# Routing of a mixture of experts cut into five pieces, ranks accumulated in PSUM, the last pair's rounds in other banks

## The chip, the cores and the metric

The kernel runs on one core of a Trainium2 chip. The metric is the device time of one execution in microseconds (us), as the median of the runs shown. A profile shows one execution in detail; all rows below come from it. The engines are TensorE (PE, its weight loads PEld), VectorE (DVE), ScalarE (ACT), GpSimd (POOL) and SyncE (SP). Each executes its own instructions in the order in which they were written; between engines only semaphores set the order.

## The reference

What is computed, cut to what matters here: 16 images of 114 tokens (a class token, 36 patches, 77 text tokens), 192 channels, 12 heads, 8 experts of which each token takes two.

```python
h = concatenate([patch_embedding(x), txt], axis=1)
h = h + attention(layernorm(h))            # q, k, v with a gated low-rank part
h = h + ffn(layernorm(h))

def ffn(x):
    scores = sqrt(softplus(flat @ gate_w))
    _, indices = top_k(scores + gate_bias, 2)
    weights = take_along_axis(scores, indices, 1)
    weights = weights / clip(weights.sum(-1), 1e-6)
    y = expert(flat, w1s, w2s, w3s)        # the shared expert, every token
    ...                                    # routed: the two chosen experts, weighted
    return y + routed
```

## The kernel before

**Stages.** After the loads and the first embeddings come 16 steps, one for each image n: attention of image n, its second layer norm, and in between the shared expert of an earlier pair of images and the routing of an earlier group. Behind step 15 stands a passage that ends the last group's routing and the shared expert of the last two pairs (6 and 7). Then the routed stage: 36 tiles of 128 rows, sorted by expert in a buffer xs in HBM, go through their expert and are added to the output.

**A step.** Each engine has its own `step(n)`. TensorE: scores, values, transposes, parts of the shared expert (three halves of a round per step), transposes of the probabilities, `spread` (line 513, widens the reciprocal row sums), `weigh_v`, `qk` of image n + 1, `project`. ScalarE: exponentials and copies out of PSUM. VectorE (line 1250): `norm2` of image n - 1, two maxima, the copy of the logits, `norm1` of image n + 2, the two row sums of the probabilities (`sum_p`, line 1058, already on VectorE), `norm1_end`, `row_sums` (reciprocal and widening), `attend_end`, `k_bias` of image n + 1, `residual` with the statistics of the second norm. GpSimd (line 944): the reciprocal deviation `rstd_of` of both norms, the square root of one group's softplus, and the scatters of normalised rows to xs.

**The shared expert.** Pairs of images in three rounds; a round fills a gate bank and an up bank of PSUM (`up_banks`, banks 4 and 5, for one round of the last pair 2 and 3), VectorE clips and multiplies (`shared_clip`, `shared_gate`, `shared_product`), `shared_down` multiplies the hidden rows by the third matrix, `shared_sum` adds the result to the residual.

**Routing.** Images form five groups (`GROUPS`: images 0 to 3, 4 to 7, 8 to 10, 11 to 13, 14 and 15). With L the last image of a group: `absolute` in step L + 1; the softplus as a series on VectorE in step L + 2 (`softplus_a`, `softplus_b`), the square root on GpSimd behind it; in step L + 3 `first_choice` and `second_choice`, the sum of both masks (PICK), on TensorE `rank` (two products: how many earlier rows of the same image took the expert, and how many of the whole image), and `rank_copy`; in step L + 4 `place_rows`, which adds the running count `run` image by image, and `shares`, the weights. Almost every one of these instructions waits for the one before (`link`, line 1141). Groups 3 and 4 end in the passage.

**Scatters.** In each step of FIRST_SCATTERS GpSimd issues the first scatter of an image, waits until it has landed, copies the second weight into the row, and issues the second scatter. The next thing in its order is `rstd_of` of image n + 3's first norm. The last five images (TAIL) are scattered in the passage, behind `fill_out`, which counts eight DMAs of filler rows issued by SyncE.

**The passage.** VectorE's order is written out at lines 1343 to 1399: choices of group 3, the last norm, the rest of group 4, the tables that tell each tile its expert and row (lines 1374 to 1393), and then the products of pair 7. SyncE loads tails of weights, then rows, once the tables and all scatters are there (lines 358 to 367). TensorE waits for all sums before it touches the first tile (line 721).

## Time and profile before

| | us |
|---|---|
| median of three runs | 586.58 (585.66 to 586.84) |
| the profiled run | 584.4 |
| its span | 582.6 |
| TensorE busy | 522.9 (90%) |
| VectorE busy | 313.0 (54%) |
| ScalarE busy | 218.9 (38%) |
| GpSimd busy | 150.7 (26%) |

How to read it: the span is from the first to the last instruction, what lies around it makes the run's time. Busy shares are means over stages with different limits: in the routed stage TensorE is busy nearly throughout, in the steps four engines pass work around. A row of an engine's order of time gives the start, the time of the instruction, engine, line, operation, what is written and read, a count, and in brackets the idle time of the engine before it and what ended that. In such a row several instructions of the same line can be merged.

### The profile page before, as it was taken

To read this page: it belongs to the slowest core of one execution; us is meant where nothing else is said; L and a number is where in the kernel's file an instruction comes from. 1 tells how busy PE (TensorE), PEld (TensorE's weight loads), DVE (VectorE), ACT (ScalarE), POOL (GpSimd) and SP (SyncE) were. 2 spreads that over 40 slices of the span, in tenths; PEclk is the share of its full clock that TensorE was granted. 3 is DMA by queue.
4 is the path that set the end of the run, shared out by engine and by line. 5 is a ranking of instruction groups with operands and counts; after the bars stand their busy time and mean duration, and the time that the engine had idled before them with its cause. 6 is when DMAs were issued, how large, how long until landed. Compare 5 with 4: busy or idle time off the path is not lost.

```text
span 582.6 us, 11081 instructions
## 1 busy us (share of the span) xinstructions
PE 522.9 (90%) x3360; PEld 389.2 (67%) x3361; DVE 313.0 (54%) x957; ACT 218.9 (38%) x657; POOL 150.7 (26%) x188
## 2 busy tenths in 40 slices
PE   4898899898888989898687999999999999999993
PEld 3776687676676867676656677766666766666663
DVE  2466778778586788776771433333333333333331
ACT  1455454453344544244201433333333333333331
POOL 0111111411234225124670122222222222222222
PEclk9899999999898999898687999999999999999997
DMA  7602333333124010019423333334333333333421
GB/s 254 176 18 75 101 102 102 114 102 95 57 90 127 19 29 10 21 31 259 112 56 106 75 81 81 84 88 89 89 83 84 85 81 81 81 81 81 84 46 14
DMA packets 42294, 50.16 MB, mean 86 GB/s; under 512 B 5473, under 2 KB 33878, under 8 KB 42134
## 3 DMA queue, kind: packets, MB, share of 16 engines
q1 hardware_dynamic: 33404, 42.67, 25.1%
q0 software_dynamic: 7744, 6.40, 7.9%
q10 hardware_dynamic: 1114, 0.68, 0.4%
q8 instruction: 18, 0.29, 0.2%
q14 instruction: 14, 0.11, 0.1%
HBM read 35.85 MB, written 13.77 MB: 85 GB/s over the span
## 4 chain that ended last, share of the span: by engine, by line
PE 68%; DVE 17%; DMA 5%; issue 4%; POOL 3%; ACT 2%; SPq 1%; POOLq 0%; DVEq 0%; ACTq 0%
PE ps L673 16%; PE ps L696 13%; PE ps L681 9%; PE ps L687 4%; PE ps L560 4%; PE ps L547 3%; DVE psum_r L1060 3%; PE ps L461 3%; PE ps L551 3%; DMA xs<-rows,slot 2%; POOL rt L928 2%; PE ps L525 2%; PE ps L490 2%; ACT prob L805 1%; PE ps L509 1%
## 5 line engine op out<-in xcount | busy, mean ns | idle before, releaser
L1403 DVE TENSOR_SCALAR ubuf<-ps 128x384 f32<-128x384 f32 x72 | 39.9, 554 | 132.1 <-PE ps L681 132.1
L985 POOL DMA_INDIRECT acc<-yout,idx x36 | 56.5, 1569 | 195.5 <-DVE meta L1415 97.5
L673 PE MATMUL ps<-w,xT 128*128 x288 | 104.8, 487 | 0.9 <-ACT xT L892 0.9
L696 PEld LDWEIGHTS ps<-wdn,hTs 128*128 128x128 f32 x432 | 69.2, 190 | 20.0 <-issue 20.0
L696 PE MATMUL ps<-wdn,hTs 128*128 x432 | 79.8, 335 | 0.7 <-ACT hTs L886 0.7
L886 ACT COPY hTs<-ps 128x384 f32<-128x384 f32 x72 | 34.4, 479 | 110.3 <-PE ps L687 110.3
L673 PEld LDWEIGHTS ps<-w,xT 128*128 128x128 f32 x288 | 49.2, 190 | 20.5 <-issue 1.1
L681 PE MATMUL ps<-wtail,xT 64*128 64x384 f32 x288 | 56.2, 508 | 0.0
L805 ACT ACTIVATE prob<-ps,smx 114x114 f32<-114x114 f32 x192 | 50.5, 404 | 0.6 <-DVE smx L1055 0.6
L547 PE MATMUL ps<-x2p,wsh 128*128 128x228 f32 x192 | 48.2, 376 | 2.6 <-DVE ubuf L1118 2.6
L919 POOL TENSOR_TENSOR st<-st,cst 114x1 f32<-114x1 f32 x32 | 8.1, 253 | 158.4 <-DVE st L1094 98.1
L882 ACT ACTIVATE gbuf<-ps 128x384 f32<-128x384 f32 x72 | 35.4, 491 | 12.0 <-PE ps L681 7.2
L547 PEld LDWEIGHTS ps<-x2p,wsh 128*128 128x128 f32 x192 | 35.1, 199 | 4.6 <-issue 4.1
L681 PEld LDWEIGHTS ps<-wtail,xT 64*128 64x128 f32 x288 | 24.8, 186 | 16.8 <-issue 7.5
L551 PE MATMUL ps<-x2p,wst 64*128 64x228 f32 x192 | 32.9, 421 | 0.0
L1421 DVE TENSOR_SCALAR yout<-ps,meta 128x192 f32<-128x192 f32 x36 | 15.1, 418 | 29.5 <-PE ps L696 29.5
L979 POOL CAST idx<-meta 128x1 uint32 (+1 forms) x36 | 27.6, 768 | 12.1 <-DMA acc<-hsum 12.1
L820 ACT ACTIVATE gbuf<-ps 128x456 f32<-128x456 f32 x24 | 13.6, 568 | 44.0 <-PE ps L551 44.0
L1055 DVE TENSOR_REDUCE smx<-ps 114x6 f32<-114x684 f32 x32 | 26.3, 865 | 5.8 <-PE ps L481 5.7
L811 ACT COPY probT<-ps 114x684 f32<-114x684 f32 x32 | 25.0, 781 | 11.6 <-PE ps L497 11.5
L461 PE MATMUL ps<-xT,wa_sb 128*128 128x114 f32 x192 | 27.6, 298 | 0.5 <-ACT xT L783 0.5
L890 ACT COPY xT<-ps 128x128 f32<-128x128 f32 x36 | 9.6, 266 | 47.7 <-PE ps L667 47.7
(164 smaller groups left out, 877.8 us busy)
## 6 DMA issues: line engine op xcount, KB each, us to landing
wtail<-in_w SPq DMA_DIRECT2D x72, 192.0 KB
w<-in_w SPq DMA_DIRECT2D x16, 384.0 KB, 4.3
xs<-filler SPq DMA_DIRECT2D x8, 582.0 KB, 8.2
wdn<-in_w SPq DMA_DIRECT2D x8, 576.0 KB, 6.4
xin<-xs SPq DMA_DIRECT2D x36, 97.0 KB
w<-in_patches SPq DMA_DIRECT2D x1, 1332.0 KB, 11.0
acc<-hsum SPq DMA_DIRECT2D x12, 85.5 KB
h<-in_txt SPq DMA_DIRECT2D x15, 57.8 KB
```

The source lines that it names most:

```text
L461: last = mm(bank(b)[:, 0:N], wa_sb[:, c, col:col + P], xT1[n % 2][:, c, :], start=(c == 0), stop=(c == 1))
L547: mm(bank(up_banks(k)[up])[:, to], wsh[:, up * I + at:up * I + at + P], x2p[p % 2][:, 0, :], start=True, stop=False)
L551: last = mm(bank(up_banks(k)[up])[:, to], wst[part, at:at + P], x2p[p % 2][part, 1, :], start=False, stop=True)
L673: mm(ps[:, 2 * up + half, 0:HALF], xT[s][:, 0, :], w13[:, e, at:at + HALF], start=True, stop=False)
L681: mm(ps[:, 2 * up + half, 0:HALF], xT[s][part, 1, :], wtail[s][part, half * HALF:(half + 1) * HALF], start=False, stop=True).then_inc(done, 1)
L696: last = mm(ps[:, 6, 0:D], hT[half][:, k, :], wdn[:, e, kk * D:(kk + 1) * D], start=(kk == 0), stop=(kk == I // P - 1))
L805: last = nc.scalar.activation(prob[0:N, a * N:(a + 1) * N], bank(a // 3)[0:N, (a % 3) * N:(a % 3 + 1) * N], ACT.Exp, bias=smx[n % 2][:, a: ...
L882: nc.scalar.activation(gbuf[half][:, 0:HALF], ps[:, half, 0:HALF], ACT.Silu).then_inc(silu_done, 1)
L886: cp(hT[half][:, :, :].rearrange("p k n -> p (k n)"), ps[:, 4 + half, 0:HALF]).then_inc(rhT_done, 1)
L979: pool.tensor_copy(idx[s][:, :], meta[:, bass.ds(t, 1), ID]).then_inc(idx_done, 1)
L985: pool.indirect_dma_start(acc[:, :], bass.IndirectOffsetOnAxis(idx[s][:, 0:1], 0), yout[s][:, :], None, compute_op=ALU.add).then_inc(y_out ...
L1403: V.tensor_scalar(ubuf[half][:, 0:HALF], ps[:, 2 + half, 0:HALF], -LIMIT, LIMIT, ALU.max, ALU.min)\
```

## The change

It does the following.

- The softplus is cut at another place (`softplus_a` has 9 of its 15 instructions). Its halves, the first choice, the second choice with placing, and the shares are five pieces with a table of steps each: `SOFT_A`, `SOFT_B`, `FIRST_CHOICE`, `SECOND_CHOICE`, `SHARES`. Group 0's softplus is in steps 5 and 6, its choices in 7 and 8, placing and shares in 8. Some pieces stand early in VectorE's step (behind the maxima), some late (before `attend_end`); `place_rows` stands between `attend_end` and `k_bias`.
- Ranks: VectorE makes prefix sums of the masks over the images of a group with two shifted additions in a buffer `before`; TensorE accumulates within-image rank and prefix in one PSUM region and the group's total in another; `place_rows` reads both from PSUM in two instructions instead of one copy and two per image. Products and casts that existed for each of the two choices become one each.
- `row_sums` moves ahead of the shared product and of `norm1_end`.
- GpSimd: the square root is in the step of `SOFT_B`, ahead of `rstd_of` of the second norm as before; the second scatters stand at the head of the next step, which is the same order; first scatters start a step later and go two or three at a time at the end; in step 15 the first scatters come before the square root and the deviation.
- Passage: pair 7's rounds 0 and 2 use banks 2 and 3; round 0 goes before pair 6's last matmuls; pair 7's last matmuls go round by round into banks 1 and 6; `shared_sum` of pair 6 moves behind the tables; the square root of group 4 goes behind the first two tail images; the loads of the second tile's weight tails go behind those of the first rows; TensorE waits for two sums fewer before the first transposes.

```diff
+SOFT_A = {5: 0, 9: 1, 12: 2, 15: 3}
+SOFT_B = {6: 0, 10: 1, 13: 2, 15: 3}
+FIRST_CHOICE = {7: 0, 11: 1, 14: 2}
+SECOND_CHOICE = {8: 0, 12: 1, 14: 2}
+SHARES = {8: 0, 13: 1, 14: 2}
+FIRST_SCATTERS = {8: (0,), 9: (1,), 10: (2,), 11: (3,), 13: (4, 5), 14: (6, 7), 15: (8, 9, 10)}
...
 def up_banks(k):
-    return (2, 3) if k == ROUNDS * (PAIRS - 1) + 1 else (4, 5)
+    return (2, 3) if k in (ROUNDS * (PAIRS - 1), ROUNDS * (PAIRS - 1) + 2) else (4, 5)
+def out_at(p, m):
+    if p == PAIRS - 1:
+        return bank(6 if m else 1)[0:N, 0:D]
+    return bank(7)[0:N, m * D:(m + 1) * D]
...
 load_tails(0, 0)
-load_tails(1, 1)
 ...
 load_rows(0, 0)
 load_rows(1, 1)
+load_tails(1, 1)
...
 def scores(n):
+    if ranked[0]:
+        pe.wait_ge(rank_read, ranked[0])
...
 def rank(g):
     pe.wait_ge(picks, g + 1)
+    mm(ranks, cst[0:N, C_TRI:C_TRI + N], before[:, 0, 2 * E:2 * E + w], start=True, stop=False)
+    mm(ranks, cst[0:N, C_ONE:C_ONE + N], before[:, 2, 0:w], start=False, stop=True)
+    mm(total, cst[0:N, C_ONE:C_ONE + N], before[:, 2, w:w + E], start=True, stop=True).then_inc(rank_ps, 1)
...
 # TensorE's step: spread(n), then
-if n - 3 in LAST_OF:
-    rank(LAST_OF[n - 3])
+if n in SECOND_CHOICE:
+    rank(SECOND_CHOICE[n])
...
 # TensorE, passage
+pe.wait_ge(pT_done, 2 * B)
+pe.wait_ge(oT_done, B)
 rank(last - 1)
+shared_in(z, 0, 0)
+shared_in(z, 0, 1)
 for m in range(2):
     shared_down(z - 1, m)
-shared_in(z, 0, 0)
-shared_in(z, 0, 1)
...
+pe.wait_ge(logit_done, B)
+for r in range(ROUNDS):
+    pe.wait_ge(hh_done, ROUNDS * z + r + 1)
+    for m in range(2):
+        for k in range(2):
+            kk = 2 * r + k
+            done = mm(out_at(z, m), hidden_of(z, r)[:, k, m * N:(m + 1) * N], wdns[:, kk * D:(kk + 1) * D], ...)
...
 # GpSimd
 def step(n):
+    seconds(n - 1)
     if n + 2 < B:
         rstd_of(n + 2, mv1, 8, rstd1)
+    if n == B - 1:
+        firsts(n)
+    if n in SOFT_B:
+        square_root(SOFT_B[n])
     rstd_of(n, mv2, 12, rstd2)
+    if n < B - 1:
+        firsts(n)
...
+seconds(B - 1)
 pool.wait_ge(fill_out, 16 * E)
+tail(0)
+tail(1)
+square_root(len(GROUPS) - 1)
+for k in range(2, TAIL):
+    tail(k)
...
 # VectorE
 def place_rows(g):
+    dve.wait_ge(rank_ps, g + 1)
+    V.tensor_tensor(rv(g, RANK), ranks..., run[:, g, :]..., ALU.add)
+    V.tensor_tensor(run[:, g + 1, :], run[:, g, :], total, ALU.add).then_inc(rank_read, 1)
+    dve.wait_ge(rank_read, g + 1)
+    link(V.tensor_tensor(rt[:, W0:W0 + 2, 0:w * E], rt[:, M1:M1 + 2, 0:w * E], twice(g, RANK), ALU.mult))
     link(V.tensor_reduce(rs[:, 6:8, 0:w], both(W0, g), AX.X, ALU.add))
+    V.tensor_copy(slot[:, :, first:first + w], rs[:, 6:8, 0:w]).then_inc(slots, 1)
...
 # VectorE's passage, in its new order
 first_choice(last - 1); norm2(B - 1); second_choice(last - 1)
 logit_copy(B - 1, ...); absolute(last)
+place_rows(last - 1); shares(last - 1); shared_clip(z - 1, 2)
 softplus_a(last); softplus_b(last)
 shared_gate(z - 1, 2); shared_product(z - 1, 2, ...)
+shared_clip(z, 0); shared_product(z, 0, SILU_LIMIT)
 first_choice(last); second_choice(last); shares(last); place_rows(last)
 ...   # tables
+shared_sum(z - 1, 0.5)
 for r in (1, 2): shared_clip(z, r); shared_product(z, r, SILU_LIMIT)
```

## Rows read from the trace of the kernel before

**Rows 1.** The page: TensorE's granted clock in 40 slices, tenths of full.
```profile
PEclk9899999999898999898687999999999999999997
```

**Rows 2.** VectorE's order of time: the statistics of the residual, steps 3, 4, 5, 14, 15.
```profile
75.05 0.36 DVE L1091 BATCH_NORM_STATS2 st<-hsum 114x6 f32<-114x192 f32 x1
...
89.13 0.36 DVE L1091 BATCH_NORM_STATS2 st<-hsum 114x6 f32<-114x192 f32 x1
...
104.81 0.36 DVE L1091 BATCH_NORM_STATS2 st<-hsum 114x6 f32<-114x192 f32 x1
...
259.35 0.36 DVE L1091 BATCH_NORM_STATS2 st<-hsum 114x6 f32<-114x192 f32 x1
...
273.93 0.36 DVE L1091 BATCH_NORM_STATS2 st<-hsum 114x6 f32<-114x192 f32 x1
```

**Rows 3.** TensorE's order of time, step 5: the two instructions that had to wait.
```profile
100.16 0.39 PE L518 MATMUL ps<-cst,r_wide 114*128 114x114 f32 x2 [0.52 <-DVE r_wide L1074]
...
103.48 0.91 PE L525 MATMUL ps<-ow_sb,oT 128*114 128x192 f32 x4 [0.68 <-DVE oT L1081]
```

**Rows 4.** GpSimd's order of time: a square root and scatters, steps 5 to 15.
```profile
103.20 5.43 POOL L928 TENSOR_TENSOR rt<-rt,cst 114x32 f32<-114x32 f32 x1 [6.10 <-DVE rt L1184]
...
159.70 1.17 POOL L932 DMA_INDIRECT xs<-rows,slot  x1 [0.30 <-issue]
165.77 0.18 POOL L957 COPY rows<-w2nd 114x1 f32<-114x1 f32 x1 [4.90 <-DMA xs<-rows,slot]
...
261.53 1.17 POOL L932 DMA_INDIRECT xs<-rows,slot  x1 [0.28 <-issue]
263.00 1.12 POOL L932 DMA_INDIRECT xs<-rows,slot  x1 [0.30 <-issue]
270.81 0.30 POOL L957 COPY rows<-w2nd 114x1 f32<-114x1 f32 x2 [6.69 <-DMA xs<-rows,slot]
```

**Rows 5.** VectorE's order of time: waits for GpSimd, steps 6, 8 and 9.
```profile
109.44 0.60 DVE L1099 TENSOR_SCALAR rows<-hsum,st 114x192 f32<-114x192 f32 x2 [2.46 <-POOL st L922]
...
151.10 0.38 DVE L1021 TENSOR_SCALAR xh<-h,st 114x192 f32<-114x192 f32 x1 [2.79 <-POOL st L922]
...
168.31 0.38 DVE L1021 TENSOR_SCALAR xh<-h,st 114x192 f32<-114x192 f32 x1 [0.72 <-POOL st L922]
```

**Rows 6.** VectorE's order of time: the softplus series; first and last of placing and shares.
```profile
101.12 1.33 DVE L1175 SCALAR_TENSOR_TENSOR rt<-rt 114x32 f32<-114x32 f32 x6
...
133.52 0.16 DVE L1234 TENSOR_TENSOR rt<-rt,run 114x8 f32<-114x8 f32 x1
...
137.37 0.15 DVE L1220 TENSOR_TENSOR w2nd<-rs 114x4 f32<-114x4 f32 x1
```

**Rows 7.** The chain that ended last, in order of time (start, us, what), the passage.
```profile
276.08 4.37 issue
...
284.18 6.92 PE ps L560 x24
...
316.82 2.84 PE ps L673 x8
```

**Rows 8.** Busy time by windows: length, five engines with counts, clock, DMA share, GB/s.
```profile
276.00:280.00 4.00, 0.08 (x2) 0.00 (x0) 1.64 (x9) 0.55 (x1) 3.62 (x4) 0.93 1.11 252
...
284.00:288.00 4.00, 3.82 (x12) 3.76 (x13) 3.42 (x20) 1.65 (x3) 2.55 (x4) 0.50 0.08 23
```

**Rows 9.** VectorE's order of time, step 4: the idle before the logits.
```profile
81.29 0.17 DVE L1107 COPY lg<-ps 114x8 f32<-114x8 f32 x1 [1.45 <-PE ps L445]
```

**Rows 10.** VectorE's order of time, passage: group 3's first choice, the tables' end.
```profile
278.12 0.18 DVE L1198 TENSOR_TENSOR rt<-rt,cst 114x24 f32<-114x24 f32 x1 [3.54 <-POOL rt L928]
...
304.47 0.17 DVE L1393 CAST etab<-tv 1x37 int32<-1x37 f32 x1
```

**Rows 11.** SyncE's order of time, passage: tails of weights, then the first rows.
```profile
305.78 4.26 SPq L355 DMA_DIRECT2D wtail<-in_w  x4
310.96 5.55 SPq L345 DMA_DIRECT2D xin<-xs  x3
```

More of the change, by code:

```diff
@@ L973, in _ @@
                 scatter_second(n, second[:, k, :])
+            rstd_of(0, mv1, 8, rstd1)
+            rstd_of(1, mv1, 8, rstd1)
+            for n in range(B):
+                step(n)
+            seconds(B - 1)
+            pool.wait_ge(fill_out, 16 * E)
+            tail(0)
[3 more added lines that the diff above has]
+                tail(k)
             def add_rows(t, s):
@@ L1009, in _ @@
                 V.memset(xh[s][:, D:2 * P], 0.0).then_inc(ones_done, 1)
+            V.memset(before[:, :, :], 0.0).then_inc(ones_done, 1)
             dve.wait_ge(pos_in, 32)
@@ L1164, in absolute, with series @@
                 V.scalar_tensor_tensor(part(g, TMP), logit(g), -1.0, logit(g), ALU.mult, ALU.max).then_inc(absl, 1)
+            def series(g, odds):
+                for c in odds:
+                    link(V.scalar_tensor_tensor(part(g, Q), part(g, Q), 1.0 / c, part(g, Z2), ALU.add, ALU.mult))
             def softplus_a(g):
@@ L1171, in softplus_a @@
                 link(V.tensor_tensor(part(g, Z), part(g, Z), part(g, U), ALU.mult))
-            def series(g, odds):
-                for c in odds:
-                    link(V.scalar_tensor_tensor(part(g, Q), part(g, Q), 1.0 / c, part(g, Z2), ALU.add, ALU.mult))
-            def softplus_b(g):
                 link(V.tensor_tensor(part(g, Z2), part(g, Z), part(g, Z), ALU.mult))
@@ L1316, in step @@
                     embedded(4)
+                if n == 14:
+                    shares(SHARES[n])
             dve.wait_ge(pos_done, 1)
@@ L1372, in then @@
                 dve.wait_ge(tstep, ends[0])
-            then(V.tensor_tensor(off[:, 0, :], run[:, :], cst[0:N, C_REG:C_REG + E], ALU.subtract))
+            then(V.tensor_tensor(off[:, 0, :], run[:, last + 1, :], cst[0:N, C_REG:C_REG + E], ALU.subtract))
             jc = jcmp[:, 0:E * MOST].rearrange("p (e j) -> p e j", e=E)
```

181 lines of the change are left out of this document (87 added, 94 removed).

## The prediction

> **What bounds the kernel now.** I read four views in this order. First the page's slices [rows 1]: TensorE's clock reads 9 from the 23rd slice to the last but one, the routed stage, which the change leaves alone; the dips lie in the sixteen steps and the passage behind them, and there the change works.
>
> Next VectorE's order of time, by the one instruction that each step has near its end, the statistics of the residual (line 1091); call its start in step n T(n). Step 4, even and without routing, takes 14.08 us (75.05 to 89.13), step 5, with a softplus, 15.68, step 15 14.58. The eleven steps 5 to 15 take 184.80 together, 89.13 to 273.93 [rows 2]. In TensorE's order of time no instruction of step 4 has an idle before it, so 14.08 is its own work. In step 5 it waits 0.52 for the widened row sums and 0.68 for the attention output [rows 3]; without them an odd step is 14.48. Eleven steps free of routing would be 5 x 14.08 + 5 x 14.48 + 14.58 = 157.4, so **routing costs 27.4 us** in them. That is what can be won there.
>
> Third, who waits for whom. GpSimd's square root of one group takes 5.43 [rows 4]. It starts when the softplus ends, late in step 5, and stands ahead of the reciprocal deviation of the step's second norm, so VectorE waits 2.46 for that [rows 5]. Then the scatters: GpSimd issues a first scatter at 159.70, does nothing until it has landed, at 165.77 (6.07) [rows 4], and only then copies a weight, issues the second scatter and makes the deviation that VectorE takes up at 168.31, 2.54 later. In step 8 such a wait held VectorE 2.79 [rows 5], and the widening of the row sums stood behind it. Last, plain instructions: a chained one of the series costs 1.33/6 = 0.22, and the 21 of placing and shares run from 133.52 to 137.52, 4.0 in one piece on the way to the attention output [rows 6].
>
> Fourth, the chain of waits behind step 15: TensorE idles 4.37, 24 matmuls take 6.92, and the first routed matmul starts at 316.82, T(15) + 42.9 [rows 7]. The granted clock reads 0.93 in 276 to 280 and 0.50, the 1.2 GHz level, in 284 to 288 [rows 8].
>
> **The change, steps 5 to 15.** Its instructions are priced at 0.22 chained and 0.2 otherwise [rows 6]. Placing with the rank copy falls, for a group of four, from 14 instructions to 7, counting the two prefix adds; shares from 8 to 7; over five groups 32 fewer, some 6.5 us of VectorE. The products that treat both choices at once have twice the columns; no row has one, it lies between one and two of the old, 0.22 to 0.44, and I take 0.22, the nearer by its single start (at 0.44 all ten add 2.2, most of it covered). The memset lies in the start, where VectorE waits for inputs: nothing, 0.2 uncovered.
>
> The widening moves ahead of the shared product and the norm's end. In odd steps that makes it about 0.8 earlier, and a late deviation no longer holds TensorE's spread and weighing. So steps 5 and 7, with 9 and 7 late instructions (2.0 and 1.6), come out at their bare 14.48. Steps 6 and 10 have six early instructions (1.3), which fit into the 1.45 that VectorE idles there before the logits [rows 9]. The square roots of steps 6 and 13 now start in mid-step and end before the second norm wants GpSimd.
>
> What is late next, step by step:
> - Step 8: the second choice, 8 instructions, 1.75, exceeds the 1.45 by 0.3; the rank's third product adds about 0.2 on TensorE: 0.5. Placing, 5 instructions, 1.1, waits for the rank between attention output and key bias; behind it stand key bias and residual, and behind these TensorE's next scores. TensorE's shared block covers the key bias; the residual comes 1.1 late.
> - Step 9: GpSimd issues the scatter of image 0 at T(8) + 2.2 (as 261.53 against 259.35 [rows 2, 4]), so the deviation is there at 2.2 + 6.07 + 2.54 = 10.8. Norm's end, shared sum and output are 1.25, nine instructions 2.0: 14.05, plus the 1.1. TensorE is ready for it at 13.15 (102.80 - 89.13 - 0.52 [rows 2, 3]): 2.0. Bounds: 0 with a landing that is covered, 5.2 with 9.28, from 261.53 to 270.81, two scatters beside the fills [rows 4].
> - Step 10's square root comes behind the second scatter of image 1: it starts near T(9) + 10.8 and ends at 16.2, so the norm in step 11 is 1.05 late: 0.75 there (0 to 4).
> - Step 12: as 8, with nine late instructions for seven: 0.8. Step 13: residual 0.5, six early instructions without an idle 0.5, seven late 0.45: 1.45.
> - Step 14: both choices, and TensorE's rank waits for the second, 1.75 behind the widening; weighing, next projection and output queue behind that wait: 1.4. Step 15: the shares at the end of 14 delay the norm: 0.4.
>
> Sum 0.5 + 2.0 + 0.75 + 0.8 + 1.45 + 1.4 + 0.4 = 7.3, so the steps give 27.4 - 7.3 = **20.1**. The scores' new wait for the read of the rank costs nothing: the key bias they also need comes later on VectorE.
>
> **The passage.** GpSimd issues three first scatters ahead of the fourth square root, 1.47 each by 261.53 and 263.00 [rows 4]. The root, at T(15) + 4.2 before (278.12), comes 4.0 later, counting a step 15 that is 0.4 longer. From root to tables it took 304.64 - 278.12 = 26.5 [rows 10]. There the chain loses instructions, but the fifth root stands behind four scatters, pair 6's last product behind a softplus, and the last rank behind 24 matmuls: by the same walk 27.5 with TensorE at full clock, 29.7 at the low level; I take +2.0. From tables to the first routed matmul it took 12.2 [rows 7, 10], the 24 matmuls whole behind the last product. Now a third of them is, 6.92/3 = 2.3, so -4.6; pair 6's sum, moved ahead of the products, gives 0.8 back: -3.8. SyncE has a floor beside it: tail loads took 4.26 ahead of the rows [rows 11]; one half is moved behind them, so the rows go out at tables + 1.14 + 2.13 + 0.92 = 4.2, and landing and turning, at most 5.86 (310.96 to 316.82), I take 3.9: 8.1, below the 8.4 of the other way. The moved loads are wanted in the second tile only, behind a whole first one. Together 4.0 + 2.0 - 3.8 = **+2.2** (-2 to +5). The rounds' other banks save a wait that VectorE covers here: nothing, 1 at most.
>
> TensorE idles about 8 us behind step 15 instead of 4.37, and the clock fell after that idle [rows 7, 8]. The Trainium skill, "TensorE: Matmul & The Clock Gate", section "What's actually happening", calls the throttled state the default, which activity releases; by it the longer idle makes a cold passage likelier, and the time that of rival 1.
>
> **Sum.** 20.1 - 2.2 = 17.9. The profiled run took 584.4, its span 582.6; the median of the three runs is 586.58, 0.4% above. The saving is taken off the median: 586.6 - 17.9 = **568.7**.
>
> **Rivals.**
> 1. Cold passage: TensorE keeps 1.2 GHz from step 15 to the routed stage. For it: the longer idle and 0.50 [rows 8]. Against: slice 21 reads 8, so it was back at full in between [rows 1]. Price: half of 6.92 for pair 6, as much for the last rounds, less the part already taken, about 6: 575.
> 2. All covered: leftovers hidden, passage even: 586.6 - 27.4 = 559. For it: TensorE goes by its own work in step 4. Against: step 9's chain of 10.8 is measured.
> 3. **Slower.** The landings become the clock of steps 9 to 12 and of the passage, since each deviation or root stands behind one. Each us over 6.07 then costs one in all five. At 17.9 / 5 + 6.07 = 9.7 us of mean landing the gain is gone; at 11 it is 568.7 + 5 x 4.9 - 1.5 = 592. For it: 9.28 with two in flight beside the fills. Against: 6.07 for one [rows 4]. The Trainium skill, "DMA: Bandwidth & Descriptors", section "Queues, rings and completion order", has an engine alternate between queues packet by packet, so a scatter shares with the fills and needn't outwait them; two landed by 270.81 while the DMA share was still 1.11 at 276 to 280 [rows 4, 8], which agrees.
> 4. The change doesn't do what it says: root and deviation still meet on GpSimd for every group, as in step 10: three stalls of 2.46 and what follows each, about 9: 578; with part of rival 3, no change.
>
> **Chances.** Forecast (562 to 573) 0.58; rivals 1 and 4, up to 585, 0.21; rival 2 0.11; within 0.2%, about what a measurement of this kernel can tell from no change, 0.03; rival 3 0.07. Faster 0.90, same 0.03, slower 0.07. Range: landings of 9.28 twice (6.4), placing uncovered three times (3.3) and the passage at +5 (2.8) give 581; the floor with the passage at -2 gives 557. Cut by a little at both ends, 559 to 580 leaves out 0.17.
>
> **What would show it.** Right: eleven steps in about 165; VectorE's waits of 2.46 and 2.79 gone or under 1.1; a wait of TensorE near 1 ahead of step 14's rank; a wait of VectorE of about 7 for the fourth root; first routed matmul near T(15) + 45; pair 7's last matmuls in thirds. Wrong: step 9 or 10 over 17.5, landings over 9, the clock at 0.50 through the whole passage, or odd steps over 15.5 that wait for nothing named here.

## The result, and the profile after it

The changed kernel takes 571.95 us (median of four runs, 571.62 to 574.10), the kernel before 586.71 beside it (585.66 to 587.16): a ratio of 0.976, 95% interval 0.973 to 0.979, 14.8 us less. The forecast was 568.7. The profiled execution took 572.19, its span 570.3.

The page of the changed kernel shows where the dips of TensorE's clock are now, as [rows 1] did for before (tenths of full speed in 40 slices of the span):

```profile
span 570.3 us, 11066 instructions
...
PEclk9898989999989999996887999999999999999998
```

The deepest slice, 6, is now the 19th, 257 to 271, right behind step 15; the 8 of the 12th slice is steps 9 and 10.

VectorE's order of time, the statistics of the residual at T(4), T(8), T(9), T(10) and T(15), the same rows as [rows 2] (start, length, engine, line, operation):

```profile
91.60 0.36 DVE L1133 BATCH_NORM_STATS2 st<-hsum 114x6 f32<-114x192 f32 x1
...
150.04 0.36 DVE L1133 BATCH_NORM_STATS2 st<-hsum 114x6 f32<-114x192 f32 x1
166.65 0.36 DVE L1133 BATCH_NORM_STATS2 st<-hsum 114x6 f32<-114x192 f32 x1
182.19 0.36 DVE L1133 BATCH_NORM_STATS2 st<-hsum 114x6 f32<-114x192 f32 x1
...
257.50 0.36 DVE L1133 BATCH_NORM_STATS2 st<-hsum 114x6 f32<-114x192 f32 x1
```

The eleven steps 5 to 15 take 257.50 - 91.60 = 165.90 for 184.80: **18.90 us saved**. From T(15) to the first routed matmul (302.44) it takes 44.94 for 42.89: 2.05 given back. From there to the end of the span it takes 267.86 for 265.78: 2.08 more. Together -14.77. That the medians differ by as much is chance: the three stretches are read from one execution of each kernel, and the experiments show that they scatter. The two profiled spans lie only 12.3 apart, because steps 0 to 4, whose code is nearly the same, took 2.47 longer in this execution (T(4) at 91.60 for 89.13); more of that at the end.

Step by step, T(n) - T(n-1) in us; "forecast" is the prediction's bare step (14.08, 14.48 or 14.58) with its leftover:

| step | 5 | 6 | 7 | 8 | 9 | 10 | 11 | 12 | 13 | 14 | 15 | sum |
|---|---|---|---|---|---|---|---|---|---|---|---|---|
| before | 15.68 | 17.79 | 16.62 | 18.30 | 16.50 | 19.45 | 16.68 | 15.08 | 18.50 | 15.62 | 14.58 | 184.80 |
| forecast | 14.48 | 14.08 | 14.48 | 14.58 | 16.48 | 14.08 | 15.23 | 14.88 | 15.93 | 15.48 | 14.98 | 164.7 |
| after | 15.00 | 14.07 | 14.39 | 14.98 | 16.61 | 15.54 | 14.54 | 15.63 | 14.39 | 15.13 | 15.62 | 165.90 |

What is left stands in steps 9 and 10, and the forecast named the place. GpSimd issues the scatter of image 0 and then waits for its landing (first two rows), so the deviation is late for VectorE (third), and TensorE waits for the attention output (fourth); in step 10 the same with image 1, and behind it the square root (fifth and sixth), which makes the second norm late in step 11 (last). The number in brackets is the idle time ahead and what ended it:

```profile
152.39 1.38 POOL L957 DMA_INDIRECT xs<-rows,slot  x1 [0.47 <-issue]
158.99 0.18 POOL L980 COPY rows<-w2nd 114x1 f32<-114x1 f32 x1 [5.22 <-DMA xs<-rows,slot]
...
161.87 0.38 DVE L1063 TENSOR_SCALAR xh<-h,st 114x192 f32<-114x192 f32 x1 [1.93 <-POOL st L947]
...
165.31 0.91 PE L537 MATMUL ps<-ow_sb,oT 128*114 128x192 f32 x4 [2.57 <-DVE oT L1123]
...
175.95 0.18 POOL L980 COPY rows<-w2nd 114x1 f32<-114x1 f32 x1 [6.28 <-DMA xs<-rows,slot]
...
178.42 5.43 POOL L953 TENSOR_TENSOR rt<-rt,cst 114x32 f32<-114x32 f32 x1
...
184.66 0.60 DVE L1141 TENSOR_SCALAR rows<-hsum,st 114x192 f32<-114x192 f32 x2 [1.26 <-POOL st L947]
```

Beside that wait of 2.57 the clock falls, by windows of TensorE (length, busy, count, granted clock, DMA share, GB/s), so step 10 pays too in this execution (in three others it kept its clock, see the experiments):

```profile
164.00:168.00 4.00, 2.69 (x12) 0.80 0.02 5
168.00:172.00 4.00, 4.00 (x32) 0.77 0.90 295
```

VectorE waits 6.54 for the fourth square root, T(15) + 7.19 where before has T(15) + 4.19 [rows 10]:

```profile
264.69 0.18 DVE L1241 TENSOR_TENSOR rt<-rt,cst 114x24 f32<-114x24 f32 x1 [6.54 <-POOL rt L953]
```

The passage, as the chain that ended last has it (start, us, what); it answers [rows 7]. First the idle of TensorE behind step 15, then the end: two of GpSimd's last four scatters, the landing of the last, SyncE's load of the rows, and the first routed matmuls:

```profile
259.18 7.73 issue
...
288.97 1.39 POOL xs L961
...
290.66 1.12 POOL xs L957
...
292.08 5.00 DMA xs<-second,slot
...
297.89 2.88 DMA xin<-xs
300.90 0.45 PE ps L689
...
302.44 3.56 PE ps L696 x5
```

In before the 24 last matmuls stood in this place, and the routed stage began at full clock [rows 7]. Now the scatters and their landing stand there. TensorE has nothing to do for 3.71 us ahead of 300.90, and the windows behind it show the first routed tile at the 1.2 GHz level:

```profile
298.00:302.00 4.00, 0.66 (x2) 0.69 0.37 96
302.00:306.00 4.00, 3.56 (x6) 0.50 0.42 121
```

### The profile page after: what moved, and what is told of

Its sections match the earlier page's. It is cut to its first block, busy times and chain, and to the rows that moved or that the text cites. A ratio compares the mean times of both kernels' runs of the same rounds, so it can differ in the third digit from the quotient of the medians.

```text
span 570.3 us, 11066 instructions
## 1 busy us (share of the span) xinstructions
PE 521.0 (91%) x3370; PEld 385.2 (68%) x3371; DVE 309.1 (54%) x926; ACT 218.1 (38%) x657; POOL 151.2 (27%) x188
## 4 chain that ended last, share of the span: by engine, by line
PE 70%; DVE 14%; DMA 5%; issue 5%; POOL 3%; ACT 2%; SPq 1%; POOLq 0%; DVEq 0%; ACTq 0%
PE ps L696 17%; PE ps L719 13%; PE ps L704 9%; PE ps L710 4%; PE ps L562 4%; PE ps L566 3%; PE ps L471 2%; PE ps L575 2%; DVE psum_r L1102 2%; PE ps L537 2%; ACT prob L830 2%; PE ps L509 2%; PE ps L502 1%; PE ps L521 1%; DMA xs<-rows,slot 1%
## 5 line engine op out<-in xcount | busy, mean ns | idle before, releaser
L696 PE MATMUL ps<-w,xT 128*128 x288 | 106.7, 494 | 0.9 <-ACT xT L917 0.9
L562 PE MATMUL ps<-x2p,wsh 128*128 128x228 f32 x192 | 49.9, 386 | 0.0
L836 ACT COPY probT<-ps 114x684 f32<-114x684 f32 x32 | 25.1, 785 | 12.2 <-PE ps L509 12.1
L509 PE MATMUL ps<-cst,prob 114*114 114x114 f32 x192 | 25.6, 270 | 2.2 <-ACT prob L830 2.2
```

Source lines behind the costliest of these rows:

```text
L509: last = nc.tensor.transpose(bank(a // 3)[0:N, (a % 3) * N:(a % 3 + 1) * N], prob[0:N, a * N:(a + 1) * N], ident[0:N, 0:N])
L562: mm(bank(up_banks(k)[up])[:, to], wsh[:, up * I + at:up * I + at + P], x2p[p % 2][:, 0, :], start=True, stop=False)
L696: mm(ps[:, 2 * up + half, 0:HALF], xT[s][:, 0, :], w13[:, e, at:at + HALF], start=True, stop=False)
```

## The experiments

Each kernel ran six times with the kernel before beside it. T(15) to the first routed matmul is called F; "routed" is the rest of the span. Sum, F and routed leave out what happens in steps 0 to 4, which the ratios contain, but they come from one profile each.

| kernel | ratio to before, 95% | median us | steps 5 to 15 | F | routed |
|---|---|---|---|---|---|
| before | 1 | 586.71 | 184.80 | 42.89 | 265.78 |
| after | 0.976 (0.973 to 0.979) | 571.95 | 165.90 | 44.94 | 267.86 |
| 1 root in its old step | 0.983 (0.978 to 0.988) | 578.50 | 171.59 | 47.06 | 268.43 |
| 2 widening late | 0.984 (0.979 to 0.989) | 578.29 | 170.71 | 46.03 | 268.13 |
| 3 second scatters late, 9 to 14 | 0.976 (0.971 to 0.981) | 573.46 | 161.59 | 51.00 | 268.30 |
| 4 fifth root earlier | 0.973 (0.968 to 0.978) | 571.24 | 163.76 | 47.76 | 267.36 |
| 5 filler behind step 15 | 0.975 (0.970 to 0.979) | 572.08 | 164.35 | 47.86 | 267.19 |
| 6 second scatters late, 9 to 12 | 0.969 (0.963 to 0.975) | 568.50 | 162.54 | 46.34 | 269.44 |
| 7 last products whole | 0.970 (0.965 to 0.976) | 570.14 | 164.95 | 45.88 | 265.78 |
| 8 old ranks and shares | 0.985 (0.978 to 0.991) | 576.76 | 169.57 | 47.56 | 268.12 |
| 9 = 6 + filler before rows | 0.968 (0.965 to 0.972) | 570.10 | 161.72 | 48.84 | 265.82 |
| 10 = 9 + rank between halves, fifth root earlier | 0.963 (0.959 to 0.966) | 565.33 | 162.31 | 44.79 | 265.83 |
| 11 = 10 + fourth root first, fifth before all tails | 0.957 (0.954 to 0.960) | 561.13 | 162.31 | 41.79 | 265.90 |
| 12 = 6 + widening late | 0.969 (0.964 to 0.974) | 570.44 | 162.98 | 44.62 | 267.58 |

The kernel before had medians of 587.9 to 589.8 beside them, so the ratios are better compared than the times.

How far one profile can be trusted shows where the code is the same. After and kernels 4, 5 and 7 have the same code up to step 14. Steps 5 to 8 and 12 to 14 agree within 0.02 us each, but steps 9 to 11 take 46.69 together in after and 45.28, 45.79 and 45.98 in the others. In the others TensorE waits 1.60 to 1.72 in step 9, not 2.57, and its clock stays full there (the window in kernel 4):

```profile
164.00:168.00 4.00, 4.00 (x37) 1.00 0.79 238
```

Step 15 took 14.90 to 15.62 in these four. After and kernels 1, 2, 6 and 12 have the same passage, and F lies between 44.62 and 47.06. A single difference within these spreads shows nothing by itself; how far before scatters is not known, since it has one profile.

**1. The cut of the softplus undone.** Theory: the gain comes from taking GpSimd's square root out of the second norm's way. Rival: the root was covered, fewer instructions and the widening made the gain.

```diff
-SOFT_B = {6: 0, 10: 1, 13: 2, 15: 3}
+SOFT_B = {5: 0, 9: 1, 12: 2, 15: 3}
 (softplus_a: 3 instructions, early in 5, 9, 12; softplus_b: 12, late in the same step)
```

> The changed kernel with one part undone: for the first three groups the softplus is no longer cut, but has its old division (four instructions early in steps 5, 9 and 12, the twelve others late in the same step), and GpSimd's square root stands again ahead of that step's second deviation. Theory (the gain comes from taking the square root out of the second norm's way): VectorE waits about 2.5 us for the second norm in steps 6, 10 and 13, and these three steps are 2 to 3.5 us longer each, 6 to 9 in all: 578 to 581. Rival (the gain comes from the fewer instructions and the earlier widening, the root was covered): waits under 1, sum of steps 5 to 15 within 1.5 of the changed kernel's 165.9, 571 to 573.5.

In the edit three instructions stand early, not four.

Measured: the steps take 5.7 more; the ratio is 0.007 higher, some 4 us, with intervals that just touch. GpSimd's and VectorE's rows of the first group, and VectorE's of the second:

```profile
104.62 5.43 POOL L953 TENSOR_TENSOR rt<-rt,cst 114x32 f32<-114x32 f32 x1 [6.23 <-DVE rt L1226]
...
110.87 0.60 DVE L1141 TENSOR_SCALAR rows<-hsum,st 114x192 f32<-114x192 f32 x2 [2.46 <-POOL st L947]
...
174.97 0.60 DVE L1141 TENSOR_SCALAR rows<-hsum,st 114x192 f32<-114x192 f32 x2 [2.46 <-POOL st L947]
```

The wait of [rows 5] is back to the hundredth, and steps 5 and 6 take 5.0 more. But the second group costs only 0.8 to 2.2 (steps 9 to 11, against the four profiles with the same code; the root leaves step 10's scatter wait and goes into step 9), the third 0.5 (12 and 13; no wait over 0.71 there). So the cut is worth 6.4 to 7.8 us in steps 5 to 14, most of it in group 0. Step 13, 18.50 in before, takes 13.70 here, so its gain is not the cut's. In before TensorE waited 1.70 in it for the widening, which stood behind the second choice, and its clock then read 0.58 (238 to 242); here, as in after, that choice is in step 14. No run puts the choice back, so this is read from the rows.

**2. The widening back at its old place.** Theory: it holds TensorE's spread in each odd step, and in step 9 the whole late deviation.

```diff
                 sum_p(n, 1)
-                row_sums(n)
 ...
                     norm1_end(n + 2)
+                row_sums(n)
```

> The changed kernel with the widening of the row sums back at its old place, behind the shared product and the end of the norm. Theory (the widening holds TensorE's spread and weighing, 0.5 to 0.8 us in each odd step and the whole wait where a deviation is late): steps 5, 7, 11, 13 are about 0.6 longer, step 9 about 2 longer, because the wait of 1.93 for the deviation then stands ahead of the widening: sum of the steps 168.5 to 171, time 574.5 to 577. Rival (TensorE waits there for the scores' softmax anyway): under 1 in all, 572 to 573.

Measured: 4.8 more in the steps, and all of it in steps 9 (17.66) and 10 (19.39); steps 5, 7 and 13 take 14.87, 14.33 and 14.62, within 0.25 of after. Steps 9 to 11 take 4.9 to 6.3 more than in the four profiles with the same code. The deviation is late as before, and now the widening and TensorE stand behind it, in step 10 first on VectorE, then on TensorE:

```profile
178.90 0.38 DVE L1063 TENSOR_SCALAR xh<-h,st 114x192 f32<-114x192 f32 x1 [2.94 <-POOL st L947]
...
179.96 0.61 PE L530 MATMUL ps<-cst,r_wide 114*128 114x114 f32 x2 [2.54 <-DVE r_wide L1116]
```

Step 9 has the same pair with 1.93 and 2.12. Behind the wait of 2.54 the clock read 0.50 (180 to 184). The part of the theory on the odd steps is refuted; the part on late deviations stands. Kernel 12 tests that further.

**3. Second scatters late in steps 9 to 14.** Theory: the landing of a first scatter is what holds steps 9 to 11. Rival: the nine late instructions of the softplus.

```diff
 def step(n):
-    seconds(n - 1)
+    if n == B - 1: seconds(n - 1)
     (deviation of norm 1, root, deviation of norm 2)
+    if n < B - 1: seconds(n - 1)
     if n < B - 1: firsts(n)
```

> The changed kernel with one thing more: in steps 9 to 14 GpSimd takes up the second scatter (the wait for the landing of the first, the copy of the weight, the issue) behind both deviations and the square root of the step, not ahead of them. Theory (a landing of 6.6 to 7.5 us holds the deviation of the first norm in step 9 and, through the square root of step 10, the second norm of step 11): the waits of 1.93, 0.59 and 1.26 go, step 9 falls from 16.6 to 14.6 to 15.2, and with the clock dip behind TensorE's wait of 2.57 the steps 9 to 11 are 3 to 5 us shorter: 567 to 569. Rival (step 9 is long because of its nine late instructions of the softplus): TensorE's wait of 2.57 for the attention output stays over 1.5, the steps are under 1 shorter: 571 to 572.

Measured: steps 9, 10 and 11 take 14.59, 14.07 and 14.45, 3.6 less than in after and 2.2 to 2.9 less than in kernels 4, 5 and 7. TensorE's wait in step 9 is 0.55. The rival is out: all its late instructions are still there. But the time is no better, since F grew from 44.94 to 51.00. GpSimd's rows at the head of step 15, and its fourth square root:

```profile
245.42 1.11 POOL L957 DMA_INDIRECT xs<-rows,slot  x1 [0.30 <-issue]
253.92 0.30 POOL L980 COPY rows<-w2nd 114x1 f32<-114x1 f32 x2 [7.38 <-DMA xs<-rows,slot]
...
261.24 4.21 POOL L953 TENSOR_TENSOR rt<-rt,cst 114x24 f32<-114x24 f32 x1
```

The late seconds of step 14 pushed the firsts of images 6 and 7 back; they landed beside the filler DMAs, 8.5 us after the second was issued, and the root stood behind: T(15) + 7.6 for + 2.9. The gain of the steps was lost in the passage.

**6. The same in steps 9 to 12 only.**

```diff
+    if n > 12: seconds(n - 1)
     (deviation of norm 1, root, deviation of norm 2)
+    if n <= 12: seconds(n - 1)
```

> The changed kernel with GpSimd's second scatters behind the deviations in steps 9 to 12 only; in steps 13 to 15 they stand as in the changed kernel. In the run in which they were late in steps 9 to 14, the steps 5 to 15 took 161.6 for 165.9, but GpSimd waited until 253.9 for the landing of images 6 and 7, 7.4 us into step 15's work, and the fourth root started at T(15) + 7.6 for + 2.9. Theory (that loss is of steps 13 and 14, where the first scatters are issued 2.8 later and land beside the fills): steps 9 to 11 stay at 14 to 14.6, the fourth root starts at T(15) + 3 to 4.5, the first routed matmul at T(15) + 45 to 47.5: 568 to 570. Rival (the fills and the scatters beside them take their time from when they are issued, and a shorter stretch of steps only meets them earlier): the fourth root still starts over T(15) + 6, 571 to 574.

Measured: steps 9 to 11 as in kernel 3, the root at 253.20 = T(15) + 2.6, F 46.34, 568.50. The theory holds. Its interval touches that of after, so the time alone doesn't separate the two; the steps do.

**12. Kernel 6 with the widening late.**

> The kernel with the second scatters late in steps 9 to 12, and the widening of the row sums back at its old place in all steps. With the widening late and the scatters early, step 9 took 17.66 and step 10 19.39, while the odd steps 5, 7 and 13 stayed where they were. Theory (the earlier widening is worth nothing by itself: it only keeps TensorE from standing behind a deviation that is late, and with the second scatters late none is): step 9 at 14.5 to 15, step 10 at 14.0 to 14.5, sum of the steps 5 to 15 within 1 of 162.5 (161.6 to 162.5 with the early widening), 567 to 570. Rival (the earlier widening shortens steps of its own accord, steps 9 to 11 above all, where the softplus and the scatters stand): sum of the steps 164.5 to 167, 570.5 to 573.

Measured: step 9 takes 14.60, step 10 14.07, the sum 162.98 for 162.54; the median, 570.44, lies 0.4 over the upper end of what was expected. In the steps the theory holds; without step 15, which scatters, the sums are 146.49 and 146.75. The earlier widening is worth 4.9 to 6.3 us beside late deviations and nothing without them. It is a shield, not a saving.

**8. Old ranks and shares at the new places.** Theory: the instructions cost their 0.2 each. Rival: VectorE has room for them.

```diff
-    mm(ranks, TRI, picks, start=True, stop=False)
-    mm(ranks, ONE, prefix, start=False, stop=True)
-    mm(total, ONE, prefix of the last)
+    mm(first half, TRI, picks); mm(second half, ONE, picks)
 (place_rows: copy out of PSUM, then two sums per image; two products, two casts; shares: two products)
```

> The changed kernel with the placing and the shares of before at the new places in the steps: ranks copied out of PSUM and summed image by image on VectorE (14 instructions for a group of four in the place of 5 and two prefix sums), two products in the place of one, two copies of slots. Theory (instructions on the way to the attention output and behind it cost their 0.2 us each): steps 8, 12 and 14 are 1 to 2 longer each, steps 9, 13 and 15 up to 0.8 longer, sum of the steps 169 to 172, and the passage 1 to 2.5 longer, for the two placings in it: 575.5 to 579. Rival (VectorE has room for them, the gain came from the order alone): sum of the steps within 1.5 of 165.9, 571.5 to 573.5.

Measured: 3.7 more in the steps (step 8 16.89 for 14.98, step 12 17.33 for 15.63, step 14 16.15, step 15 16.41), 576.76. Steps 9 and 10 are shorter, 15.32 and 14.26, against the expectation; image 0's scatter landed after 5.17 here, and TensorE waited 1.37. F is 2.6 more than in after, but only 0.5 over the longest F of the same passage, so a price in the passage is not shown. VectorE's rows of the placing in step 8, the copy out of PSUM and the last of 13 behind it, with the key bias that had to wait:

```profile
144.61 0.21 DVE L1274 COPY rt<-ps 114x64 f32<-114x64 f32 x1
...
147.25 0.16 DVE L1285 CAST slot<-rs 114x4 uint32<-114x4 f32 x1
147.44 0.95 DVE L1083 SCALAR_TENSOR_TENSOR kT<-ps,bqk_sb 64x228 f32<-64x228 f32 x2
```

Fourteen instructions in 2.8 us, 0.20 each, on the way to the residual. In the steps the theory holds.

**4. Fifth root earlier.** Theory: the passage is bound by GpSimd's series of roots and scatters. Rival: by TensorE's own work.

```diff
 tail(0)
-tail(1)
 square_root(last group)
-for k in range(2, TAIL): tail(k)
+for k in range(1, TAIL): tail(k)
```

> The changed kernel with GpSimd's fifth square root behind the two scatters of image 11, not behind the four of images 11 and 12. Theory (the passage is bound by GpSimd: root, slots of the last group, then four scatters one after the other, then their landing): the fifth root starts about 2.5 us earlier (276 for 278.55), the tables come 2.5 earlier, the last scatter is issued 2 to 2.8 earlier, and the first routed matmul comes at T(15) + 42 to 43 for 44.9; time 568.5 to 570 (567 if the first tile then runs at full clock). Rival (TensorE's own work behind step 15, from 266.91 on, sets the first routed matmul): T(15) + 44.3 to 45, 571.5 to 572.5.

Measured: the root starts 1.6 earlier against T(15), yet F is 47.76, longer than either theory gave. TensorE's and VectorE's rows:

```profile
273.56 7.15 PE L575 MATMUL ps<-wdns,hTs 128*114 128x192 f32 x24 [2.80 <-DVE hTs L1169]
...
284.36 0.17 DVE L1275 TENSOR_TENSOR rt<-ps,run 114x16 f32<-114x16 f32 x1 [4.34 <-PE ps L549]
```

VectorE now waits 4.34 for the last rank, which stands behind pair 6's 24 matmuls, and these took 7.15 at the low level, where after's took 4.16. As these rows read, neither engine alone is the bound: which of them is depends on TensorE's clock. The time gives no verdict, since the interval of the ratio reaches into that of after.

**5. Filler in the idle behind step 15.** Theory: keep TensorE busy there, and the clock and the passage hold.

```diff
+for k in range(24): mm(bank(2)[:, 0:N2], wdns[:, 0:P], wsh[:, 0:N2])
 pe.wait_ge(h2_done, B)
```

> The changed kernel with 24 more matmuls whose result nobody reads (128x228, into a bank that is free by then) ahead of TensorE's wait behind step 15, where it idles 7.73 us in the trace. Theory (the length of the passage hangs on TensorE's clock: 24 matmuls of pair 6 take 4.16 at full clock, 5.84 or 7.15 where the clock still reads 0.50, and the last rank stands behind them): the granted clock reads 0.9 to 1.0 from T(15) + 12 on, pair 6 takes 4.2, the first routed matmul comes at T(15) + 43.5 to 45, as the best passage so far or better, and the runs lie closer together: 569.5 to 571.5. Rival (the passage is bound by GpSimd's series of roots and scatters whatever the clock): T(15) + 44.9 to 48 as in the other traces, 571.5 to 574.

Measured: F 47.86 and 572.08, no gain. TensorE's filler and pair 6; then its clock by windows. A matmul in the program leaves two records, so the filler has 48; the 24 of pair 6, here and in the prediction, are records of 12:

```profile
256.81 9.99 PE L661 MATMUL ps<-wsh,wdns 128*128 128x228 f32 x48
...
275.76 7.07 PE L575 MATMUL ps<-wdns,hTs 128*114 128x192 f32 x24 [4.15 <-DVE hTs L1172]
```

```profile
260.00:264.00 4.00, 4.00 (x23) 1.00 0.53 142
...
272.00:276.00 4.00, 0.23 (x1) 0.86 0.17 45
276.00:280.00 4.00, 4.00 (x13) 0.50 0.18 49
```

The filler did bring the clock from 0.77 in 256 to 260 to full from 260 on (first row). The Trainium skill, "TensorE: Matmul & The Clock Gate", section "What's actually happening", has activity release the throttled state, and this row agrees. But TensorE then finished its two rounds sooner, waited 4.15 for VectorE's last product, and the clock fell there. The theory fails: the full clock was not kept over that idle.

**7. Last products whole.** The prediction gave the thirds 4.6 us.

```diff
+pe.wait_ge(hh_done, all rounds)
 for r in range(ROUNDS):
-    pe.wait_ge(hh_done, ROUNDS * z + r + 1)
```

> The changed kernel with one part undone: pair 7's 24 last matmuls stand whole behind its last product, not a third behind each product. The prediction gave that part 4.6 us. Theory from the trace (the rows of the first tile come at 300.9, bound by the four last scatters and their landing, 3.7 after TensorE was done): the matmuls run from about 295 to 300 to 302, and the first routed matmul moves by 0 to 1.5: 572 to 573.5. Rival (the term of the prediction): the first routed matmul 4 to 4.6 later, 576 to 577.

Measured: F 0.94 longer, but the routed stage 2.08 shorter, 570.14, below what either theory gave: nothing lost, and F + routed, 311.66, is below all five kernels with after's passage (312.20 to 315.78). The matmuls run up to the rows (first fence), and the first tile finds a full clock (the window behind 302):

```profile
295.00 7.06 PE L682 MATMUL ps<-wdns,prob 128*114 128x192 f32 x24 [5.22 <-DVE prob L1170]
```

```profile
302.00:306.00 4.00, 2.25 (x9) 1.00 0.54 163
```

**9. Filler before the rows, on kernel 6.** Theory: the idle ahead of the first routed tile is what makes the routed stage longer.

```diff
 done.then_inc(y_ps, 1)
+for k in range(16): mm(bank(5)[:, 0:N2], wdns[:, 0:P], wsh[:, 0:N2])
```

> The kernel with the second scatters late in steps 9 to 12, and behind TensorE's last products 16 matmuls more whose result nobody reads (128x228), to fill the 3.7 to 5 us in which TensorE waits for the rows of the first tile. Theory (the idle ahead of the first routed tile takes the clock to 0.50, and the first tile pays for it: the routed stage took 265.8 where the last products reached up to the rows, 267.4 to 269.4 where TensorE idled): granted clock 1.00 in the 8 us behind the first routed matmul, routed stage 265.5 to 266.5, first routed matmul not moved by more than 0.5; 565.5 to 567 for 568.5. Rival (the first tile is slow because of its own loads): routed stage 267.4 to 269.4, 568 to 569.

Measured: routed 265.82 for 269.44, so the mechanism holds. The time does not follow: 570.10 is above what either theory gave, and the first routed matmul came 2.5 later (F 48.84 for 46.34). The filler took 6.74, more than the idle that it was to fill, and ended some 2.9 behind the rows, which VectorE's first use of them puts at 298.62:

```profile
294.75 6.74 PE L686 MATMUL ps<-wsh,wdns 128*128 128x228 f32 x32
...
302.58 2.84 PE L698 MATMUL ps<-w,xT 128*128 x8 [0.88 <-ACT xT L919]
```

**10 and 11. The passage in another order.** Kernel 10 puts the last rank between the two halves of pair 6's matmuls and the fifth root behind the first tail; kernel 11 also puts the fourth root and the deviation ahead of the three first scatters, as before had it, and the fifth root ahead of all tails.

```diff
 10: shared_down(z - 1, 0)
+    shared_in(z, 1, 0); shared_in(z, 1, 1); rank(last)
     shared_down(z - 1, 1)
     GpSimd, passage: tail(0)
-    tail(1)
     square_root(last group)
+    tail(1)
 11: step 15: seconds(14)
-    firsts(15)
     square_root(3); deviation
+    firsts(15)
     passage:
-    tail(0)
     square_root(last group)
+    tail(0)
```

> The kernel before in this list with two edits of the passage: GpSimd's fifth square root behind the scatters of image 11 alone, and TensorE's last rank between the two halves of pair 6's 24 matmuls, not behind both. Theory (the path to the rows is the fifth root, the second choice, the last rank, the slots, four scatters, their landing; the earlier root alone brought nothing because VectorE then waited 4.3 us for a rank behind 24 matmuls at the low clock): the fifth root starts at T(15) + 18 to 18.5 for + 20.75, VectorE's wait for the last rank falls under 1, the last slots come 3 to 4 earlier than T(15) + 30.7, the first routed matmul comes at T(15) + 42.5 to 44: 562.5 to 565. Rival (TensorE's serial work is the bound: 24 matmuls at the low clock, pair 7's three rounds, its products): under 1 earlier, 565 to 567.

> The kernel before in this list with GpSimd's order at the end of before: in step 15 the fourth square root and the second deviation stand ahead of the first scatters of images 8 to 10, and the fifth root ahead of all scatters of the last groups. The prediction gave the three scatters ahead of the fourth root 4.0 us of the passage. Theory of the prediction: VectorE's wait of 6 to 7 for the fourth root falls under 3, first choice and second norm 3.5 to 4.3 earlier, and so the first routed matmul 2 to 4 earlier, T(15) + 39 to 42: 559.5 to 562. Rival (GpSimd's issues are one series of 1.4 us each, and what is put behind the root is only missing later: from T(15) to the last scatter it has 13 scatters, two roots and a wait for a landing): the fifth root comes 2 earlier but the last scatters are issued at the same time, within 1 of the run before.

Measured: kernel 10 565.33, F 44.79, both just over what its theory gave; the slots come at T(15) + 28.5 for + 30.7 in kernel 6, 2.2 and not 3 to 4 earlier, and VectorE's wait for the last rank is still 2.16 and not under 1. Kernel 11 **561.13**, F 41.79, 3.0 shorter than kernel 10. In kernel 11 GpSimd's fourth and fifth roots and its last scatter, VectorE's first choice, and the end of the passage on TensorE:

```profile
250.31 4.21 POOL L955 TENSOR_TENSOR rt<-rt,cst 114x24 f32<-114x24 f32 x1
...
254.56 0.18 DVE L1241 TENSOR_TENSOR rt<-rt,cst 114x24 f32<-114x24 f32 x1 [2.30 <-POOL rt L955]
...
266.52 3.43 POOL L955 TENSOR_TENSOR rt<-rt,cst 114x16 f32<-114x16 f32 x1
...
283.04 1.18 POOL L963 DMA_INDIRECT xs<-second,slot  x1 [0.30 <-issue]
...
293.40 2.84 PE L698 MATMUL ps<-w,xT 128*128 x8 [0.88 <-ACT xT L919]
```

VectorE's first choice comes at T(15) + 2.95 for + 6.62 in kernel 10 and + 7.19 in after: the 4 us that the prediction put on the three scatters ahead of the root are there, nearly whole. How the 3.0 us of F divide between the fourth root and the fifth, which both moved, was not tried. The rival of kernel 11, that GpSimd's series only moves its work, is out: the last scatter is issued 2.7 earlier against T(15). Kernel 11 is the fastest seen, 2.0% under the changed kernel by the two ratios, whose intervals lie apart.

## Why the prediction was right or wrong

**The size of the total.** Forecast -17.9, measured -14.8. In the two profiles the steps gave 18.90 for 20.1, the passage cost 2.05 for 2.2, and the routed stage cost 2.08 that the sum didn't have. That last term, the one that the sum put at nothing, is most of what is missing. The other two scatter: over the profiles with the same code the steps gave 18.9 to 21.0 and the passage cost 1.7 to 4.2.

**The bound.** Read rightly: the waits of TensorE for the row sums and the attention output, and behind them GpSimd. In the eleven steps TensorE's waits for these two were 9.1 + 7.9 = 17.0 us in before; after, by who waits for whom (total, times, longest), one of the two lines is left, that of the attention output:

```profile
PE ps L537 <- DVE oT L1123: 5.4, 3, 2.6
```

Kernels 1, 2 and 8 each undo one part, and cost 5.7, 4.8 and 3.7 against after in the steps, 14.2 of 18.9 if they add up; the new places of choices and scatters were not undone by a run. Of the signs, VectorE's wait for the fourth root came, 6.54 for about 7; its other waits are not all under 1.1: 1.93 is left in step 9 and 1.26 in step 11.

**The step in which a root meets the second norm.** Right in group 0 (5.0 us, kernel 1); steps in which nothing meets came out at 14.07 to 14.54, about the prediction's bare steps. For groups 1 and 2, of which rival 4 counted a stall of 2.46 each and more, kernel 1 shows only 0.8 to 2.2 and 0.5. By the rows the gain there came with the new places of the scatters and the choices (step 13: the second choice ahead of the widening) more than with the cut.

**The widening.** The prediction said that in odd steps it comes 0.8 earlier and so brings steps 5 and 7 to 14.48. They came out at 15.00 and 14.39, and kernel 2 shows that the widening has no part in it. What it does is the other half of the sentence: a late deviation no longer holds the spread, 4.9 to 6.3 us.

**The landing of a scatter, steps 9 to 11.** The chain of step 9 was right in its place and nearly in its size: the landing took 6.60 for 6.07, TensorE's wait 2.57 for 2.0, the step 16.61 for 16.48. In after the clock fell beside this wait: step 10 lost 1.46, forecast nothing, while the square root behind the second scatter, 0.75 in step 11, cost 0.06 there. In kernels 4, 5 and 7 the clock held, step 10 lost 0.34 to 1.08, and step 11 took 15.10, 0.62 over the bare step, near the forecast. Steps 9 to 11 together took 45.28 to 46.69 for the forecast 45.79. Kernels 3 and 6 take all of it away, 2.2 to 3.6 us by the three steps.

**The small leftovers.** Step 8 came out 0.9 over the bare step for 0.5. Steps 12, 13, 14 and 15 were forecast 0.8, 1.45, 1.4 and 0.4 over the bare step; they are 1.55, -0.09, 1.05 and 1.04 over it. The rank of step 14 held TensorE only 0.26, not near 1. The sum of the four, 3.55 for 4.05, was better than its parts, and step 15 alone scatters by 0.7. Its 14.58 was no bare step either: in before the whole softplus of group 3 stands in it. The price of 0.2 for an instruction held (kernel 8), also for the products of twice the columns (0.18 to 0.22 in after).

**The passage.** Its sum was right by luck: its terms were not. The fourth root was 3.0 later for VectorE, not 4.0; from the root to the tables it took 26.2 for 26.5 in before, -0.3 and not +2.0; from the tables to the first routed matmul 11.6 for 12.2, -0.6 and not -3.8. The step that failed is the last: the floor beside TensorE's way was put on SyncE's queue, 8.1, and the scatters and their landing were forgotten, which end the chain of after. So the 4.6 of the thirds could not be had; kernel 7 gives them back at no loss. By the chain, moving tail loads behind the rows bought nothing either, since SyncE waits for the scatters; no run moves them back.

**The first routed tile.** "A third of them is, 6.92/3" made TensorE idle where it had been busy, and nobody asked what that does to the clock. It costs 2.1 us in after. Kernels 7, 9, 10 and 11, in which TensorE is busy up to the rows, have a routed stage of 265.78 to 265.90, as before had; the nine others 267.19 to 269.44.

**The rivals.** The cold passage came about in part: the clock read 0.50 from 262 to 274 in after, and behind it pair 6's matmuls took 4.16, but 5.55 to 7.15 in kernels 3, 4, 5, 6 and 7. Landings as GpSimd's clock did not reach the 9.7 at which that rival decides: 6.60 and 7.46 in steps 9 and 10, then 3.3 and 3.6. What speaks for it is kernel 3, where a landing of 8.5 beside the fills, issued later, went with the loss of all that the three steps gained.

## What to carry to other kernels

When an engine that makes something small for everybody (here GpSimd's deviations) also issues a DMA and waits for its landing, put what waits for the landing behind all that others wait for; that was worth 2.2 to 3.6 us in three steps here. Before a matmul chain is cut so that it ends earlier, look for what else ends at that place: if the data come later anyway, the engine only idles, and here its clock fell for the next stage. Before a difference between two profiles is explained, look at what profiles of the same code differ by. And a move that looks like a saving may be a shield against a wait; once the wait is gone, it is worth nothing.

## What the runs showed of the hardware

**The same code at two speeds.** In steps 2 and 3 after and its twelve variants have the same instructions (kernels 2 and 12 with the widening later), and no routing stands there. Step 2 took 13.87 to 13.89 in five profiles and 15.37 to 16.96 in the other eight; T(4) lies between 88.08 and 93.82. TensorE's clock in the same stretch, first in after, then in kernel 6:

```profile
52.00:56.00 4.00, 3.54 (x19) 0.72 0.67 223
```

```profile
52.00:56.00 4.00, 3.80 (x27) 1.00 0.67 223
```

What decides between the two was not tried. T(4) differs by up to 5.7 us with it, more than most of the edits are worth; that is why steps and stretches were compared here, and not times alone. Steps 9 to 11 and the passage scatter too, but less.

**An idle of 1.5 us and the clock.** Pair 6's matmuls ran at full clock behind an idle of 1.50 in after, and mostly at the low level behind one of 1.55 in kernel 6 (6.95 us for 4.16). Ahead of it TensorE had done the same instructions in both, 8.8 us of work that began at 0.50; in after the clock came back toward their end (0.80 in 274 to 278), in kernel 6 only within the 24. Kernel 12 took 4.16 behind an idle of 1.73, kernel 9 6.47 behind 1.49. Neither the idle nor the work ahead of it tells them apart; this stays open.

**Landings.** The prediction read 6.07 us as the landing of one scatter by itself. It was not by itself. In after the scatters of images 0 and 1 (issued at 152.39 and 168.49) landed after 6.60 and 7.46 us, those of images 2 and 3 (184.94 and 198.58) after 3.28 and 3.56, the same bytes each time. The windows of their time (length, TensorE busy, count, clock, DMA share, GB/s):

```profile
152.00:156.00 4.00, 4.00 (x35) 1.00 0.93 309
...
184.90:188.20 3.30, 3.30 (x28) 1.00 0.11 29
198.50:202.10 3.60, 3.60 (x29) 1.00 0.27 76
```

Beside the first two SyncE loads the weights of one expert each (the row of 168 to 172 above, share 0.90, is the second), beside the other two nothing large. Before shows the same: the scatters of images 0 to 2, issued at 141.23, 159.70 and 178.91, each 0.5 to 3.4 us behind SyncE's last load of an expert's weights, landed after 7.31, 6.07 and 4.85, those of images 3 to 6, with no such load, after 3.13 to 3.67. So the long wait of steps 9 and 10 goes with the weight loads; a run that moves these loads was not made. Two scatters beside the fills landed 7.55 us after the second was issued, at 253.09, while SyncE was issuing fills until 256.0. The Trainium skill, "DMA: Bandwidth & Descriptors", section "Queues, rings and completion order", has an engine alternate between queues packet by packet: that the scatters come home before the fills end, but later than the two of step 13 (3.34 us behind the second, issued at 230.09, at a DMA share of 0.21), agrees.
